# Two more pairs' logits transposed on TensorE, and new instruction lists for the first five and last two steps

**Profiler page.** One profiled execution on the slowest core, in us unless ns is written; L12 is line 12 of the kernel. 1 busy time (PEld: TensorE's weight loads), 2 busy tenths in 40 slices (PEclk: granted clock), 3 DMA queues, 4 the chain that ended last, 5 costly groups with the idle time before them and its releaser, 6 DMA issues. The chain is left out here.

```text
span 634.3 us, 16395 instructions
## 1 busy us (share of the span) xinstructions
PE 616.5 (97%) x4030; PEld 569.8 (90%) x4030; DVE 540.7 (85%) x2120; ACT 520.1 (82%) x1221; POOL 305.2 (48%) x718
## 2 busy tenths in 40 slices
PE   7899999999999999999999999999999999999995
PEld 7788999999999999999999999999999999999874
DVE  4678989889889888888988988988898898898874
ACT  4687888888888888888888888888888888888771
POOL 2564455455554544545454554454454454544330
PEclk9899999999999999999999999999999999999998
DMA  7123433433443434443343343344344334333211
GB/s 224 35 68 83 110 85 101 109 91 91 108 100 83 111 98 88 108 110 83 100 108 90 93 108 100 85 111 107 80 106 109 83 100 108 99 85 95 72 36 51
DMA packets 115337, 60.46 MB, mean 95 GB/s; under 512 B 56625, under 2 KB 115314, under 8 KB 115314
## 3 DMA queue, kind: packets, MB, share of 16 engines
q1 hardware_dynamic: 115314, 60.19, 36.5%
HBM read 43.13 MB, written 16.84 MB: 95 GB/s over the span
## 5 line engine op out<-in xcount | busy, mean ns | idle before, releaser
L1064 PE MATMUL DD<-w_hi,h_hi 128*128 128x512 f32 x256 | 107.4, 420 | 0.5
L1064 PE MATMUL DD<-w_lo,h_hi 128*128 128x512 f32 x256 | 100.3, 392 | 0.0
L440 POOL TENSOR_TENSOR p_lo<-p2s,p_hi 128x512 fp32r<-128x512 f32 x64 | 76.8, 1200 | 42.4 <-ACT p_hi L599 42.4
L1064 PE MATMUL A<-w_hi,h_hi 128*128 128x384 f32 x256 | 92.8, 363 | 1.2 <-ACT h_hi L542 0.8
L1064 PE MATMUL A<-w_lo,h_hi 128*128 128x384 f32 x256 | 87.0, 340 | 0.0
L1068 PE MATMUL DD<-w_hi,h_lo 128*128 128x512 f32 x256 | 79.1, 390 | 0.0
L1077 PE MATMUL T<-ident,xn 128*128 128x128 f32 x512 | 77.6, 274 | 0.2 <-ACT xn L534 0.2
L408 POOL TENSOR_TENSOR var<-mv,eps_c 128x2 f32<-128x2 f32 x64 | 12.7, 198 | 133.9 <-DVE mv L783 133.9
L1064 PE MATMUL CC<-w_hi,h_hi 128*128 128x258 f32 x256 | 72.4, 304 | 0.7 <-DVE h_lo L795 0.7
L534 ACT ACTIVATE xn<-x1s,nmr,rstd 128x256 f32<-128x256 f32 x128 | 69.1, 587 | 1.1 <-POOL nmr L419 1.1
L525 ACT ACTIVATE xn<-xs,nmr,rstd 128x256 f32<-128x256 f32 x128 | 69.4, 591 | 0.4 <-POOL nmr L401 0.4
(11 more groups left out here) (116 smaller groups left out, 1918.3 us busy)
## 6 DMA issues: line engine op xcount, KB each, us to landing
xs<-x_dram SPq DMA_DIRECT2D x64, 256.0 KB, 3.1
adjs<-adj_dram SPq DMA_DIRECT2D x64, 256.0 KB, 2.8
out_dram<-ys SPq DMA_DIRECT2D x64, 256.0 KB, 2.2
sj<-sj_dram SPq DMA_DIRECT2D x62, 128.0 KB, 3.1
sj_row<-p2s SPq DMA_DIRECT2D x124, 0.5 KB, 2.5
wrow<-wcol SPq DMA_DIRECT2D x118, 0.5 KB, 2.0
wsm<-wprob SPq DMA_DIRECT2D x118, 0.5 KB, 2.0
sj_dram<-sj_row SPq DMA_DIRECT2D x62, 1.0 KB
```

The costliest lines, as they stand in the source:

```text
L440: pool.tensor_tensor(out=p2_lo[:, r], in0=p2s[:, r, :, 0:D], in1=p2_hi[:, r].bitcast(F32), op=ALU.subtract).then_inc(p2_lo_ready, 1)
L1064: nc.tensor.matmul(out_, h_hi[:, c, g], w[:, c], start=(c == 0 and n == 0), stop=False)
```

**Starting point.**

- launch, median of 3: 635.56 us
- profiled execution: time / span: 636.21 / 634.3 us
- PE busy: 616.5 us (97%)
- DVE busy: 540.7 us (85%)
- ACT busy: 520.1 us (82%)
- POOL busy: 305.2 us (48%)
- TensorE granted clock, mean: 0.992

**Reference program.**

```python
# x (128,128,256), adj (128,128,128) of 0 and 1, float32
h = relu(layernorm(x)); q, k = split(h @ W_qk.T); v = h @ W_v.T          # layer 0
w = softmax(sum_m((q @ k.T) / 8 * adj), over the nodes)                   # one weight per node
x = x + w * v
h = relu(layernorm(x)); Xw = h @ Wv + bv                                  # layer 1
sj, si = Xw @ aw[:256], Xw @ aw[256:]
e = leaky_relu(sj[None, :] + si[:, None] + ab, 0.2)                       # sj along the rows
alpha = adj * exp(e); T = alpha / (alpha.sum(-1) + 1e-12)
H = h @ Wk[0] + (T @ h) @ Wk[1] + (T @ T @ h) @ Wk[2] + bk.sum(0)
out = x + relu(H)
```

**Change tried.**

`LOGITS_ON_PE` gains pairs 0 and 1. Their three DMAs each leave the sync engine's list, and `logits_to_rows(p[0])` and `logits_to_rows(p[1])` enter TensorE's `fill`. Since the transposed logits lie in T0, `transpose_xn0` of pairs 4 and 5 now waits for `exps` of pairs 0 and 1. In `fill` and `drain` of all five engines stages change places; `step` is as it was. The `drain` lists, and those of the POOL engine, are left out below: they hold the same stages in another order. In `drain` TensorE takes `transpose_xn0(p[7])` before `qkv_lo(p[6])`, and `first_weights(p[3], 0)` before `third_weight(p[5])`.

```diff
@@ -23,7 +23,9 @@
 TINY = 1e-12
 
 SOFTMAX_ON_PE = (0, 1, 2, 3, 63)
-LOGITS_ON_PE = (62, 63)
+LOGITS_ON_PE = (0, 1, 62, 63)
+
+LOGITS_BEHIND = 3
 
 
 class Pair(namedtuple("Pair", "base j pairs peeled")):
...
@@ -312,26 +314,20 @@
                 load_fold()
                 load_x(p[1])
                 load_x(p[2])
+                load_x(p[3])
                 load_w2()
-                load_x(p[3])
                 load_adj(p[0])
                 load_w01()
                 load_adj(p[1])
+                load_x(p[4])
                 load_adj(p[2])
+                load_x(p[5])
+                load_x(p[6])
                 load_adj(p[3])
-                load_x(p[4])
-                load_x(p[5])
-                logits_to_row(p[0])
-                row_to_dram(p[0])
-                load_x(p[6])
-                dram_to_all(p[0])
-                logits_to_row(p[1])
-                row_to_dram(p[1])
                 load_adj(p[4])
-                dram_to_all(p[1])
                 load_x(p[7])
+                scores_to_rows(p[4])
                 logits_to_row(p[2])
-                scores_to_rows(p[4])
 
             def step(p):
                 load_adj(p)
...
@@ -616,43 +612,43 @@
                 split_w0()
                 norm_x(p[0])
                 split_h0(p[0])
-                split_w2()
                 norm_x(p[1])
                 save_qkv(p[0])
                 split_h0(p[1])
+                split_w2()
+                split_w01()
                 softmax_exp(p[0])
                 norm_x(p[2])
-                split_w01()
                 save_qkv(p[1])
+                split_logit_weights()
                 split_h0(p[2])
                 norm_x(p[3])
+                softmax_exp(p[1])
                 norm_x1(p[0])
-                softmax_exp(p[1])
+                save_qkv(p[2])
                 split_h1(p[0])
-                split_logit_weights()
-                save_qkv(p[2])
                 split_h0(p[3])
+                softmax_exp(p[2])
+                norm_x(p[4])
                 save_p2(p[0])
-                norm_x(p[4])
-                softmax_exp(p[2])
                 norm_x1(p[1])
+                exps(p[0])
                 split_h1(p[1])
                 split_p2(p[0])
                 save_qkv(p[3])
+                norm_x1(p[2])
                 split_h0(p[4])
+                transition(p[0])
                 save_p2(p[1])
-                norm_x1(p[2])
-                exps(p[0])
+                split_h1(p[2])
+                split_p2(p[1])
                 softmax_exp(p[3])
-                split_p2(p[1])
-                split_h1(p[2])
                 save_qkv(p[4])
+                exps(p[1])
+                save_p2(p[2])
                 norm_x(p[5])
-                transition(p[0])
-                save_p2(p[2])
+                split_transition(p[0])
                 split_h0(p[5])
-                split_transition(p[0])
-                exps(p[1])
                 norm_x(p[6])
 
             def step(p):
...
@@ -908,56 +904,56 @@
                 statistics0(p[1])
                 moments0(p[1])
                 split_h0(p[0])
+                statistics0(p[2])
+                fold_logit_weights()
+                moments0(p[2])
                 fold_constants()
-                statistics0(p[2])
-                moments0(p[2])
                 statistics0(p[3])
                 scores(p[0])
+                split_h0(p[1])
                 score_bias(p[0])
-                split_h0(p[1])
                 softmax(p[0])
                 moments0(p[3])
                 make_x1(p[0])
                 statistics1(p[0])
+                scores(p[1])
                 moments1(p[0])
-                scores(p[1])
                 split_h0(p[2])
                 score_bias(p[1])
+                softmax(p[1])
                 statistics0(p[4])
-                softmax(p[1])
-                fold_logit_weights()
+                make_x1(p[1])
                 moments0(p[4])
+                statistics1(p[1])
+                scores(p[2])
                 split_h1(p[0])
-                make_x1(p[1])
-                statistics1(p[1])
+                score_bias(p[2])
                 moments1(p[1])
-                scores(p[2])
-                score_bias(p[2])
                 split_h0(p[3])
                 softmax(p[2])
                 make_x1(p[2])
                 statistics1(p[2])
+                moments1(p[2])
+                edge_max(p[0])
                 split_h1(p[1])
-                moments1(p[2])
                 statistics0(p[5])
                 moments0(p[5])
+                edge_weights(p[0])
+                row_norm(p[0])
                 scores(p[3])
                 split_h0(p[4])
                 score_bias(p[3])
+                split_h1(p[2])
+                softmax(p[3])
                 statistics0(p[6])
                 moments0(p[6])
-                edge_max(p[0])
-                edge_weights(p[0])
-                softmax(p[3])
-                split_h1(p[2])
-                row_norm(p[0])
+                scores(p[4])
                 make_x1(p[3])
                 statistics1(p[3])
-                scores(p[4])
+                edge_max(p[1])
+                split_transition(p[0])
                 moments1(p[3])
-                split_transition(p[0])
                 split_h0(p[5])
-                edge_max(p[1])
 
             def step(p):
                 edge_weights(p.at(-4))
...
@@ -1081,6 +1077,9 @@
                 pe.wait_ge(xn0_ready, p.done())
                 if p.exists(-1):
                     pe.wait_ge(h0_lo_ready, p.done(-1))
+
+                if p.at(-LOGITS_BEHIND - 1).number(*LOGITS_ON_PE):
+                    pe.wait_ge(exps_ready, p.done(-LOGITS_BEHIND - 1))
                 transpose_h(T0h, xn0).then_inc(tr0_done, 1)
 
             def transpose_xn1(p):
...
@@ -1133,8 +1132,8 @@
             def logits_to_rows(p):
                 pe.wait_ge(p2_saved, p.done())
 
-                pe.wait_ge(h0_lo_ready, PAIRS)
-                if p.at(-1).number(*LOGITS_ON_PE):
+                pe.wait_ge(h0_lo_ready, p.done(LOGITS_BEHIND) if p.exists(LOGITS_BEHIND) else PAIRS)
+                if p.exists(-1) and p.at(-1).number(*LOGITS_ON_PE):
                     pe.wait_ge(exps_ready, p.done(-1))
                 for g in range(G):
                     last = nc.tensor.transpose(logit_rows(p, g), p2s[:, p.slot(2), g, SJ:SJ + 1].broadcast_to([P, P]),
...
@@ -1225,48 +1224,50 @@
             def fill(p):
                 fold_constants()
                 transpose_xn0(p[0])
+                fold_logit_weights()
                 qkv_hi(p[0], 0)
                 qkv_lo(p[0], 0)
                 qkv_second(p[0])
                 transpose_xn0(p[1])
                 adjacency_k(p[0])
                 scores_to_rows(p[0])
-                fold_logit_weights()
                 qkv_hi(p[1], 0)
-                softmax_to_columns(p[0])
                 qkv_lo(p[1], 0)
                 qkv_second(p[1])
+                softmax_to_columns(p[0])
                 transpose_xn0(p[2])
                 adjacency_k(p[1])
+                scores_to_rows(p[1])
                 qkv_hi(p[2], 0)
-                scores_to_rows(p[1])
-                transpose_xn0(p[3])
                 qkv_lo(p[2], 0)
-                transpose_xn1(p[0])
                 qkv_second(p[2])
                 softmax_to_columns(p[1])
+                transpose_xn1(p[0])
+                adjacency_k(p[2])
+                transpose_xn0(p[3])
+                scores_to_rows(p[2])
                 third_weight(p[0])
-                adjacency_k(p[2])
-                scores_to_rows(p[2])
+                softmax_to_columns(p[2])
                 qkv_hi(p[3], 0)
-                softmax_to_columns(p[2])
+                logits_to_rows(p[0])
                 qkv_lo(p[3], 0)
                 transpose_xn1(p[1])
                 qkv_second(p[3])
                 transpose_xn0(p[4])
                 third_weight(p[1])
                 adjacency_k(p[3])
+                transpose_xn1(p[2])
+                qkv_hi(p[4], 0)
                 scores_to_rows(p[3])
-                qkv_hi(p[4], 0)
-                transpose_xn1(p[2])
                 qkv_lo(p[4], 0)
                 qkv_second(p[4])
+                logits_to_rows(p[1])
+                third_weight(p[2])
+                adjacency_k(p[4])
+                softmax_to_columns(p[3])
                 first_weights(p[0], 0)
-                softmax_to_columns(p[3])
-                third_weight(p[2])
+                transpose_transition(p[0])
                 transpose_xn0(p[5])
-                transpose_transition(p[0])
-                adjacency_k(p[4])
                 first_weights(p[0], 1)
                 second_hop(p[0])
```

More of the change, by code:

```diff
@@ L353, in drain @@
                 logits_to_row(p[4])
+                row_to_dram(p[4])
                 store_y(p[1])
-                row_to_dram(p[4])
```

(64 more changed lines are left out.)

**After the run.** New time over old: 0.990, so faster.

| | before | after |
|---|---|---|
| launch, median of 7 runs each | 636.92 us (633.48 to 638.27) | 630.14 us (629.62 to 631.05) |
| ratio | | 0.990, 95% interval 0.9879 to 0.9921 |
| profiled execution: time / span | 636.21 / 634.3 us | 630.25 / 628.4 us |
| PE busy | 616.5 us | 614.3 us (98%) |
| DVE / ACT / POOL busy | 540.7 / 520.1 / 305.2 us | 537.3 / 520.5 / 305.2 us |

The kernel is 1% faster. The last two rows place nearly all of it: `first_hop(p[0])` belongs to the first step after the fill, and TensorE reaches it 5.56 us earlier; all the rest of the span, middle and drain together, changed by 0.3 us.

What follows compares the result with a forecast made beforehand. The prediction took TensorE to bound the kernel, with changes only in fill and drain. Its terms, -3.1 - 0.5 + 0.9 - 0.5 = -3.2 us, gave 632.4 us, range 628.8 to 636.8.

Steps and rivals of the forecast that it cites:

- the largest term, 3.1 us: Fill: the gap before pair 2's softmax columns (1.5 us) and the second lower clock stretch (1.6 us) both go.
- TensorE bounds the kernel and the middle will not change: Middle of the span: TensorE busy 189.78 of 190 us, `step` unchanged, so those steps should cost the same.
- the second stretch at 1.2 GHz: Fill: lower TensorE clock beginning right at the 1.52 us gap, expected to go with it, 1.6 us.
- What the clock costs: Fill, 10 to 40 us: two windows at granted clock 0.83 and 0.84 cost about 1.7 and 1.6 us of work.
- The first stretch at 1.2 GHz: Fill: the earlier lower-clock stretch, read as costing about 1.7 us; no gain from it in the sum.
- In the fill TensorE did not wait for: Fill: each pair's three logits DMAs leave the sync queue, but TensorE did not wait for them; no term.
- gap of 1.01 us: Ahead of pair 0's first hop at 49.77 us: TensorE's gap should shrink by about 0.5 us.
- Four transposes cost 0.9 us: TensorE: the change adds four transposes, two pairs at 0.43 us, 0.9 us in all.
- the feared stalls behind the exponentials: Transposes of pairs 4 and 5 stall, 3.0 us plus 1.6 us of lower clock, giving 640 us; slower by over 1%: 0.05.
- The drain's gaps are short, and its new order gives 0.5 us: Drain: longest TensorE gap among those shown is 0.45 us; the new order was given a gain of 0.5 us.

**Why the prediction was right in direction and range, and half the size.**

The prediction said 632.4 us, 3.2 us less than before, with a range of 628.8 to 636.8. Measured were 630.14 us and a ratio of 0.990: faster, in the range, but by about twice what was forecast (5.9 us between the two profiled spans). **The main cause is that the fill lets TensorE start the steady work 5.56 us earlier (pair 0's first hop, in the first step after the fill, at 44.21 us instead of 49.77), while the rest of the span changed by 0.3 us. Two parts of the change were each taken back alone, and each cost part of it: with the logits of pairs 0 and 1 sent through DRAM again, and the stages that need them moved back in the lists, the first hop stood 2.37 us later; with the stage that folds the logit weights moved from an early gap back to its old place, it stood 1.92 us later.** Those kernels took 634.37 and 633.10 us. The two prices are of separate runs and need not add, and the rest of the 5.56 us was not taken apart.

The forecast gave a chance of 0.10 to a gain of over 1%, and the measured 1.0% (interval 0.8 to 1.2%) lies on that line. The sign and the range came out right partly by luck: the largest term, 3.1 us, stood on a reordering that gave nothing when it was made alone, and the path that did pay was put at nothing.

- *TensorE bounds the kernel and the middle will not change.* Right. From the first hop of pair 0 to the end the span was 584.5 us before and 584.2 us after, and in seven variants it stayed within 584.1 to 584.9.
- *The gap of 1.52 us ahead of pair 2's softmax columns goes, and the second stretch at 1.2 GHz with it, for 3.1 us.* Both did go, but the term was mis-sized and the mechanism is not the one that pays. With only that reordering made in the old kernel, the gap closed, three others of 0.88, 0.89 and 0.52 us opened, the clock fell elsewhere, and the time was the same (ratio 1.0011). In this kernel the work that covered one wait uncovered others, since other engines' chains decided when TensorE could go on.
- *What the clock costs.* Read from the windows as 1.7 + 1.6 us, it is worth less in time. With spare matmuls in the second gap the clock stayed full there and the first hop came 1.0 us earlier. Of 51 executions of the old kernel, the 14 with a mean clock of 0.997 or more took 635.08 us (median), the 12 with 0.993 or less 636.66 us: 1.6 us between them. All seven timed executions of the new kernel had 0.999. So at full clock some 5 us of the gain remain: most of it is not the clock.
- *The first stretch at 1.2 GHz and the early gap of 0.78 us.* The stretch was seen and no change of it was forecast, and the gap has no term in the sum. Both go in the new kernel, and with the folding stage put back at its old place both return.
- *"In the fill TensorE did not wait for" the three DMAs of the logits, so taking them away is worth nothing.* This is the step that failed. No wait of TensorE names them, but they stand further back. In the kernel before the row of pair 0's logits landed at about 35.1 us, and its exponentials stood in ScalarE's list at 37.19. VectorE's weights from them ended at 40.21 and freed the adjacency buffer that pair 4's load took at 40.24; pair 4's scores went out as a row at 44.98; VectorE stood 2.14 us for that row, with the low part of `u` behind it; and TensorE's gap of 1.01 us named only `u`. With the logits transposed on TensorE, the exponentials start at 28.01 us, 7 us before the row landed in the old kernel, VectorE's wait ends at 42.43 us, and TensorE doesn't wait for `u` at pair 0's first hop. With the new lists but the logits through DRAM, the exponentials were at 36.66 us, VectorE's wait was back (to 45.65 us, after 0.84 us of idle) and the first hop stood at 46.58 us. The row there had landed at about 35.1 us, so up to 1.5 us of that delay can be the place in the list and not the DMAs; no run separates them. The gap of 1.01 us was expected to shrink by half; it went altogether.
- *Four transposes cost 0.9 us.* Mis-sized. 0.43 us is the overlapped duration of two; from the start of each two to the next matmul it is 0.19 us (27.18 to 27.37) and 0.13 us (35.37 to 35.50), 0.3 us in all. They don't hold up T0, the bank that they share with the transposes of later pairs, but by little: pair 0's exponentials end at 29.14 us and `transpose_xn0(p[4])` starts at 29.70; pair 1's end at 37.41 and `transpose_xn0(p[5])` starts at 39.17. TensorE has no wait ahead of either, so the feared stalls behind the exponentials, which would have given 640 us, did not come about.
- *The drain's gaps are short, and its new order gives 0.5 us.* With the old drain put back the profiled span was 628.6 us against 628.4, and the median 630.84 us against 630.14, so the size is not refuted. The reading of the gaps was wrong: the kernel before has two gaps of 1.41 us near the end, both for the low part of `u`, and both are still there after the change.

An account by TensorE's own time agrees roughly: waits up to the first hop fell from 6.56 to 3.02 us, some 3 us of slow clock went, and 0.3 us of transposes came; 6.2 us by this estimate against 5.56 measured.

**What to carry to other kernels.**

In a fill, don't price a gap by its length: the one of 1.52 us, closed alone, came back as three others. Follow the engine that ended it back through its own list and its waits to the DMAs behind them (here a row of logits, a load into a buffer that had to come free, and a row of scores, none of which TensorE's own waits named), and note at each step whether a wait or only the place in the list set the time. A shorter path and the order that uses it belong together: by launch times the path for pair 0 alone, in nearly the old lists, gave about 2 us, the new lists with the old path about 2, and all of it together more than 6.

**What the runs showed of the hardware that was not expected.**

- A small VectorE operation was held by GpSimd. In the kernel before `wprob` of pair 2 took 1.07 us, where the same operation of pair 0 took 0.27 us (at 15.81); it started while GpSimd split a weight matrix, and ended just behind it. VectorE's and GpSimd's timelines:

```profile
29.11 1.07 DVE L843 TENSOR_SCALAR wprob<-wexp,wrec 2x128 f32<-2x128 f32 x1
```

```profile
28.84 1.27 POOL L455 TENSOR_TENSOR w_lo<-w_f,w_hi 128x512 fp32r<-128x512 f32 x1
```

  By these durations it made 0.8 of the 1.52 us of the gap. The Trainium skill, "SBUF — State Buffer", section "Who interferes with whom", says that these two engines share a pair of SBUF ports, that for a VectorE instruction in a mode that uses both ports whoever issues first holds the pair for its whole instruction, and that `tensor_scalar` can enter such a mode. By that rule, the trace agrees: 28.84 + 1.27 is 30.11 us, and `wprob` ended at 30.18. In the kernel after the same happens to pair 3 (1.18 us at 35.29, with GpSimd busy from 35.10 to 36.39) and TensorE doesn't wait for it; pair 1's operation, which started at 20.86, just ahead of GpSimd's split at 20.94, took 0.27 us. In the old kernel with only the third weight and pair 2's exponential moved, pair 2's operation started at 27.88, GpSimd's split at 29.99, and the operation took 0.27 us. Moving GpSimd's split alone was not tried.
- The clock fell to 1.2 GHz twice in the old kernel's fill, where TensorE's longest wait from 10 us on was 1.52 us, and not in the same measure in every execution: the mean clock of 51 of them ranged from 0.992 to 1.000. The Trainium skill, "TensorE: Matmul & The Clock Gate", section "What's actually happening", names two levels, 1.2 and 2.4 GHz; the trace agrees: its matmuls of 384 columns start 0.17 us apart at full clock and 0.32 us apart in the stretch. The first stretch did not hang on the gap of 0.78 us: with that gap filled by spare matmuls it stood as before. In the profiles that have it TensorE had just done the eight matmuls of two columns that fold the logit weights (from 14.6 us; the clock fell at about 16), and in those where they come earlier it is missing, but one profile has them late and no fall in 10 to 20 us, so this is an association and no more.
